# A fifth weight buffer, one head added straight out of PSUM, and the last chunks stored over two queues

### What does this kernel compute?

```python
feat_proj = (feats @ fc_w + fc_b).reshape(bs, n, HEADS, dim).transpose(0, 2, 1, 3)
q = feat_proj @ q_w + q_b
k = feat_proj @ k_w + k_b
logits = q + jnp.swapaxes(k, -1, -2)
masked = logits + (1.0 - adj_mat[:, None]) * NEG
masked = jax.nn.leaky_relu(masked, negative_slope=0.01)
attn = jax.nn.softmax(masked, axis=-1)
out = (attn @ feat_proj).transpose(0, 2, 1, 3).reshape(bs, n, HEADS * dim)
out = jax.nn.sigmoid(out @ fp_w + fp_b + feats)
x = _layernorm(x + out)
```

### What was edited?

The weights get a fifth buffer. Up to head 5 of the first batch they are made three heads ahead; in the step of head 5 two heads of weights are made, and from then on they are made four heads ahead. In the last batch the inversion of the row sums moves to the end of its step, as in the other batches. Head 6 of the last batch isn't scaled by ACT into z any more: DVE multiplies it by the inverse sums and adds it to acc in four instructions that read PSUM. The last two chunks, stored in one DMA from SP's queue before, are stored by two: chunk 3 from SP's queue, chunk 2 from ACT's.

```diff
-    NP = 4
-    AHEAD = 3
+    NP = 5
+    AHEAD = 4
+    STEADY = 5
+    DIRECT = H - 2
...
-            for half in range(2):
-                sp.wait_ge(s_res_h, half + 1)
-                if half == 1:
-                    sp.wait_ge(s_res_v, 1)
-                sp.dma_start(out_v[LAST][:, 2 * half:2 * half + 2, :],
-                             result[LAST % 2][:, 2 * half:2 * half + 2, :]).then_inc(s_out[LAST % 2], 16)
+            sp.wait_ge(s_res_h, 1)
+            sp.dma_start(out_v[LAST][:, 0:2, :], result[LAST % 2][:, 0:2, :]).then_inc(s_out[LAST % 2], 16)
+            sp.wait_ge(s_res_v, 1)
+            sp.dma_start(out_v[LAST][:, 3, :], result[LAST % 2][:, 3, :]).then_inc(s_out[LAST % 2], 16)
             sp.wait_ge(s_out[0], 16 * (BATCHES // 2))
             sp.wait_ge(s_out[1], 16 * (BATCHES // 2 + 1))
+            sp.wait_ge(s_out_act, 16)
...
-                    if not (b == LAST and h == H - 1):
+                    if not (b == LAST and h >= DIRECT):
                         scale_head(b, h)
...
                 a.then_inc(s_res_h, 1)
+            act.wait_ge(s_res_h, 2)
+            act.dma_start(out_v[LAST][:, 2, :], result[LAST % 2][:, 2, :]).then_inc(s_out_act, 16)
...
+            def add_direct():
+                dve.wait_ge(s_sum, 2 * (H * LAST + DIRECT) + 2)
+                dve.wait_ge(s_acc, acc_steps(LAST, DIRECT) - 1)
+                for ic in range(NC):
+                    a = dve.scalar_tensor_tensor(out=acc[LAST % 2][:, ic, :],
+                                                 in0=head_out(DIRECT, slice(0, D))[:, ic // 2, ic % 2, :],
+                                                 scalar=row_inv[DIRECT % 2][:, ic:ic + 1], in1=acc[LAST % 2][:, ic, :],
+                                                 op0=ALU.mult, op1=ALU.add)
+                a.then_inc(s_acc, 1)
...
-            for h in range(AHEAD):
+            for h in range(AHEAD - 1):
                 weights(0, h)
...
-                    if first or (b == LAST and h < H - 1):
+                    if first:
                         invert_sums(b, h)
-                    if h + AHEAD < H:
-                        weights(b, h + AHEAD)
-                    elif b < LAST:
-                        weights(b + 1, h + AHEAD - H)
-                    if h > 0:
+
+                    n = H * b + h
+                    if n <= STEADY:
+                        weights((n + AHEAD - 1) // H, (n + AHEAD - 1) % H)
+                    if n >= STEADY and n + AHEAD < H * BATCHES:
+                        weights((n + AHEAD) // H, (n + AHEAD) % H)
+                    if b == LAST and h - 1 == DIRECT:
+                        pass
+                    elif h > 0:
                         add_head(b, h - 1)
...
-                    if b < LAST and not first:
+                    if not first and n < H * BATCHES - 1:
                         invert_sums(b, h)
+                    if b == LAST and h == DIRECT:
+                        add_direct()
...
-                    dve.wait_ge(s_z, H * BATCHES - 1)
+                    dve.wait_ge(s_z, H * LAST + DIRECT)
```

More of the change, by code:

```diff
@@ L132, in graph_attention_resnorm @@
         s_out = [sem(f"out_stored{n}") for n in range(2)]
+        s_out_act = sem("last_out_chunk_stored")
         s_warm = sem("ones_ready")
```

### Where does the old version spend its time?

How to read it: one execution, slowest core, us unless ns; L and a number is a source line. 1 busy time by engine, 2 the same in 40 slices (tenths; PEclk the granted TensorE clock), 3 DMA queues, 4 the chain that set the end, 5 groups by cost and what they waited for, 6 DMA issues and landing times.

```text
span 600.9 us, 12216 instructions
## 1 busy us (share of the span) xinstructions
PE 591.0 (98%) x4468; PEld 518.0 (86%) x4468; DVE 536.9 (89%) x1201; ACT 327.8 (55%) x1146; POOL 62.3 (10%) x69
## 2 busy tenths in 40 slices
PE   9999999999999999999999999999999999999994
PEld 5688979889898898989889898898989889898994
DVE  3996998989989899898989989899898989989696
ACT  2476357562655637655563645666465563655533
POOL 5301020110202002020100202002020200100001
PEclk9999999999999999999999999999999999999998
DMA  5936334053263412434044342402434042050001
GB/s 148 257 126 264 53 71 159 18 91 121 54 228 54 143 34 54 158 63 168 17 95 171 52 158 49 165 34 54 159 53 159 24 101 96 10 159 1 19 2 35
DMA packets 34203, 58.25 MB, mean 97 GB/s; under 512 B 1736, under 2 KB 26712, under 8 KB 32096
## 3 DMA queue, kind: packets, MB, share of 16 engines
q1 hardware_dynamic: 24672, 47.34, 22.8%
q0 software_dynamic: 8896, 9.45, 10.4%
q10 hardware_dynamic: 576, 0.69, 0.3%
HBM read 60.59 MB, written 5.27 MB: 110 GB/s over the span
## 4 chain that ended last, share of the span: by engine, by line
PE 98%; DVE 1%; ACT 0%; issue 0%; POOL 0%; POOLq 0%; DVEq 0%
PE ps_head L613 76%; PE ps_proj L608 19%; PE ps_rows L554 1%; PE ps_misc L511 1%; PE ps_proj L520 0%; PE ps_head L528 0%; PE ps_misc L585 0%; PE ps_misc L593 0%; DVE acc L910 0%; DVE acc L815 0%; ACT G L410 0%; PE ps_misc L545 0%; PE ps_rows L540 0%; PE ps_rows L545 0%; POOL rstd L356 0%
## 5 line engine op out<-in xcount | busy, mean ns | idle before, releaser
L613 PEld LDWEIGHTS ps_head<-G,W 128*128 128x128 f32 x4096 | 468.3, 192 | 35.0 <-issue 33.8
L613 PE MATMUL ps_head<-G,W 128*128 128x129 f32 x4096 | 470.8, 275 | 0.6 <-ACT G L410 0.6
L778 DVE SCALAR_TENSOR_TENSOR W<-C_bc,cols,adj 128x512 f32<-128x512 f32 x480 | 339.0, 768 | 0.1
L420 ACT ACTIVATE z<-ps_head,row_inv 128x128 f32<-128x128 f32 x508 | 144.9, 369 | 250.9 <-DVE row_inv L796 250.9
L410 ACT ACTIVATE G<-ps_proj,cols 128x128 f32<-128x128 f32 x480 | 130.8, 408 | 0.0
L608 PE MATMUL ps_proj<-V,xT 128*128 128x512 f32 x256 | 121.7, 596 | 0.0
L807 DVE TENSOR_TENSOR acc<-z,acc 128x512 f32<-128x512 f32 x111 | 75.9, 684 | 0.1
L608 PEld LDWEIGHTS ps_proj<-V,xT 128*128 128x128 f32 x256 | 43.4, 191 | 32.2 <-issue 30.3
L346 POOL TENSOR_TENSOR rstd<-var_eps,small 128x4 f32<-128x4 f32 x15 | 15.5, 1031 | 478.0 <-DVE var_eps L838 478.0
L793 DVE TENSOR_SCALAR row_sum<-ps_head 128x4 f32<-128x4 f32 x127 | 20.0, 157 | 39.6 <-PE ps_head L613 39.3
L796 DVE RECIPROCAL row_inv<-row_sum 128x4 f32<-128x4 f32 x127 | 22.6, 178 | 4.4
(11 more groups left out here) (82 smaller groups left out, 105.9 us busy)
## 6 DMA issues: line engine op xcount, KB each, us to landing
C_bc<-rows_dram SPq DMA_DIRECT2D x15, 1536.0 KB, 8.5
adj<-in_adjT POOLq DMA_DIRECT2D x16, 512.0 KB, 5.8
C_bc<-rows_dram SPq DMA_DIRECT2D x15, 512.0 KB, 5.1
x_in<-in_x SPq DMA_DIRECT2D x16, 256.0 KB, 2.8
out<-result SPq DMA_DIRECT2D x15, 256.0 KB, 2.4
xT<-in_xT SPq DMA_DIRECT2D x3, 1024.0 KB, 10.6
C_bc<-first_dram SPq DMA_DIRECT2D x1, 1024.0 KB, 8.0
rows_dram<-rows SPq DMA_DIRECT2D x4, 256.0 KB
```

What stands on the lines that cost most here:

```text
L420: a = act.activation(z[h % 2][:, ic, :], head_out(h, slice(0, D))[:, ic // 2, ic % 2, :], ACT.Copy, scale=row_inv[h % 2][:, ic:ic + 1])
L613: return pe.matmul(ps_head[n % 2][:, ic // 2, o:o + COLS], W[n % NP][:, jc, ic * P:(ic + 1) * P], G[(n // H) % 2][:, jc, n % H, :], start= ...
L778: dve.scalar_tensor_tensor(out=W[n % NP][:, jc, :], in0=C, scalar=t_cols[:, jc, h:h + 1], in1=adj[b % 3][:, jc, :], op0=ALU.max, op1=ALU.m ...
```

### What were the times without the change?

| | |
|---|---|
| time, median of 3 runs | 602.29 us (601.53 to 602.42) |
| profiled execution: its own time, its span | 602.71 us, 600.9 us |
| PE busy | 591.0 us, 98% |
| DVE busy | 536.9 us, 89% |
| ACT busy | 327.8 us, 55% |
| granted TensorE clock, mean | 0.997 |
| store of one batch's output, issue to landing | 2.4 us |

### Faster or slower?

The edit hardly moved the run time (-0.18%).

| | before | after |
|---|---|---|
| time, median of 15 runs each | 602.49 us (601.53 to 603.36) | 601.28 us (600.54 to 602.42) |
| ratio, 95% interval | | 0.9982 (0.9975 to 0.9989) |
| profiled execution: its own time, its span | 602.71, 600.9 us | 601.91, 600.1 us |

The kernel became 0.18% faster. By the ratio that is 1.08 us of 602.5 us, with an interval from 0.7 to 1.5 us; the two medians differ by 1.21 us and the spans of the profiled executions by 0.8 us.

What follows compares the result with a forecast made beforehand. PE was taken to bound the kernel up to the last head (busy 591.0 of 600.9 us). An earlier last-head take-up, 0.95 us, plus the split store, 0.15 us, gave 1.1 us: 601.2 us predicted, range 600.5 to 602.1 us.

Steps and rivals of the forecast that it cites:

- the sum: Forecast gain at the end of the kernel: 0.95 us plus 0.15 us, 1.1 us in all.
- its first term: In the last batch, DVE takes up the first half of the last head about 0.95 us earlier.
- its second: At the final store, half as much ships behind ACT's last result, saving perhaps 0.15 us.
- PE bounds the kernel up to the last head, and a fifth buffer brings the steady part nothing: Fifteen batches ahead of the last: PE busy 591.0 of 600.9 us, so no gain from the buffer.
- The two heads of weights made in one step in the first batch are absorbed: Head 5, first batch: doubled weights fall into steps in which PE also projects, and should cost nothing.
- One head of weights moves into DVE's 3.20 us of idle time, so DVE reaches heads 4 to 6 earlier: Last batch, before head 0's sums: 2.71 us of weights fill idle time; heads 4 to 6 come some microseconds earlier.
- PE's wait of 0.16 us for z goes: Before the last head of the last batch, PE's 0.16 us wait for z disappears.
- The direct add of head 6 costs DVE about twice 0.62 us: Last batch: DVE's direct add takes about twice 0.62 us and ends about 590.6 us.
- The last head's first half is in PSUM before DVE takes it up, and can be taken up about 0.95 us earlier: Last batch: in PSUM with drain near 590.9 us, taken up at 591.85 us before; about 0.95 us earlier now.
- The second half follows 2.02 us behind, and the tail moves with it: Last head: second half's sums near 592.9 us, and the chain up to ACT's last result moves too.
- The split store saves perhaps 0.15 us: End of the kernel: half as much is shipped behind ACT's last result, perhaps 0.15 us less.
- Danger: inversions behind weights and statistics make z late and stall PE: Last batch: some 0.4 us of slack at head 5; otherwise about 603.7 us; chance of slower by over 0.2% 0.06.

### Why the prediction held in time, and which steps of it missed

The kernel became 0.18% faster (602.49 to 601.28 us; 1.08 us by the ratio), where 1.1 us was predicted. The main cause: in the last batch the inversions moved to the end of their steps, so that head 5's add and the mean's no longer stand behind DVE's wait for head 6, in front of the last head. The direct add and the fifth buffer add to this; without the new order the two together gained nothing. Taking up a head means here that DVE begins to read its row sums out of PSUM. Counted from the take-up of batch 14's last head, which waits for PE in every kernel, DVE took up the last head's first half after 27.87 us before and after 26.80 us now, and the whole tail behind it moved along (36.92 to 35.93 us to the end). With the inversions of the last batch put back ahead of the weights and all else of the change left in, the kernel took 1.0008 (0.9999 to 1.0017) of the time before, and the take-up came after 28.30 us. The new order alone on the kernel before gave 27.58 us, 0.29 of the 1.07 us.

That the sum came out so close is partly luck: its first term was 0.12 us too small and its second 0.15 us too large. The moment of the last head's take-up was forecast from when PE would have it, and that held; what frees DVE by then was laid to the wrong part of the change.

- *PE bounds the kernel up to the last head, and a fifth buffer brings the steady part nothing.* Held. With the fifth buffer and weights four heads ahead put alone into the kernel before, the ratio was 0.9996 (0.9987 to 1.0005) and the distance to the end 36.91 against 36.92 us.
- *The two heads of weights made in one step in the first batch are absorbed.* Held as far as the runs show: with the buffer alone, which has the doubled step too, no time was lost, and no wait of PE for weights or z appears in the trace.
- *One head of weights moves into DVE's 3.20 us of idle time, so DVE reaches heads 4 to 6 earlier.* The idle time was filled, but this is the step that missed in its mechanism. First, the new order fills it and not the buffer: with five buffers and the old order the 3.20 us of idle stayed; with four buffers and the new order alone they were gone. Second, DVE took up head 4 by 0.88 us and head 5 by 1.90 us earlier, but head 6 not at all: 25.01 us behind the take-up of batch 14's last head before and after. It was not late there in the kernel before, which waited 0.33 us for PE. What shrank is the stretch from head 6's take-up to the last head's, from 2.86 to 1.79 us. The prediction named the new order only as a danger and left out that it takes head 5's add (0.68 us) and the mean's (1.14 us) from behind the wait for head 6. The order alone brings the stretch to 2.19 us, and the direct add takes off 0.40 us more. With the fifth buffer alone the wait for head 6 only grew to 2.53 us, and the stretch stayed at 2.85 us.
- *PE's wait of 0.16 us for z goes.* Held, and worth nothing by itself: with the fifth buffer alone it went as well, with no gain in time, as DVE's work ended last. The sum rightly took its gain from DVE and not from this wait.
- *The direct add of head 6 costs DVE about twice 0.62 us.* Measured 1.13 us for its four instructions. It replaces an add of 0.69 us and, on the path, ACT's scaling of 1.14 us. With head 6 scaled by ACT again the take-up came 0.40 us later. In the old order the direct add harms instead: 28.30 us with it, 27.86 us in the kernel that has the old order and the fifth buffer alone. There ACT scales head 6 while DVE still runs the adds of head 5 and of the mean, so its 1.14 us cost nothing, and the direct add only makes DVE's last step longer. The Trainium skill, "VectorE: DVE Perf Modes", section "The TRN2 errata — SBUF-src ops pay a fixed extra latency per instruction", says that many small tiles pay this latency each, where one large tile pays it once. The trace agrees for operands in SBUF: the mean's add takes 1.14 us for four instructions of 128 columns, and one instruction of the same kind with 512 columns 0.69 us. The direct add reads one operand from PSUM and one from SBUF, and took about the same, 1.13 us.
- *The last head's first half is in PSUM before DVE takes it up, and can be taken up about 0.95 us earlier.* Held: 1.07 us in the traces counted as above. The new limit is PE, for which DVE now waits 0.25 us there.
- *The second half follows 2.02 us behind, and the tail moves with it.* Held to the hundredth: 592.99 less 590.97 us is 2.02 us.
- *The split store saves perhaps 0.15 us.* This is the term of the sum that missed; no row stood behind it. With one store for the last two chunks again the kernel took 0.9980 of before, against 0.9982 with the split, and from the start of ACT's last result to the end of the span it took 2.81 us, against 2.87 us with the split. Landing takes 1.8 us for 64 KB as for 128 KB, so halving the bytes brings it no sooner. The Trainium skill, "DMA: Bandwidth & Descriptors", under "Issuing engines are not separate DMA queues", says that DMAs issued from several engines run on the same 16 DMA engines and save only the time to issue them. The traces agree that little can be had from a second queue, and here not even the issue was done sooner: SP's took 0.47 us beside ACT's and 0.37 us alone, and the last issue ended 0.88 us behind the start of ACT's last result with two queues, 0.89 us with one.
- *Danger: inversions behind weights and statistics make z late and stall PE.* It did not come with five buffers. z of head 3, the one that came closest, was ready at 581.45 us. The sums of head 4 were due at about 582.04 us, one head of 3.57 us ahead of those of head 5 at 585.61, and PE wants the buffer for the next head about 0.23 us ahead of such a row (in the kernel before it began to wait at 588.76 us, and the row stood at 588.99). That leaves some 0.4 us of slack, an estimate, as was predicted. With four buffers and the new order PE does wait, at head 6, for 0.16 to 0.17 us. That is no more than it waited before, at the last head.

How the gain divides depends on the order of adding. One way, by the distance to the end: the new order alone 0.34 us; with the direct add and the split store 0.74 us (the kernel with four buffers); with the fifth buffer 0.99 us. Taken back one at a time from the full change, order costs 1.46 us, direct add 0.37 us, buffer 0.25 us, split store -0.06 us. The spans are given to 0.1 us and there is one trace for each kernel, so the smaller of these are good to 0.1 us at best. The timed ratios are too wide to tell these parts from each other, except for the old order. The parts need each other: the direct add pays only where DVE would else wait for ACT's scaling, and the buffer only together with the new order, where it lets DVE take up head 6 at 25.01 instead of 25.4 us. The direct add was not tried by itself on the kernel before, so its effect there stays open; with the old order and five buffers it costs 0.44 us of take-up.

### What carries over to other kernels?

Before an in-order engine waits for the bottleneck's last results, look for work in its program behind that wait that is already ready, and put it ahead. Idle time before such a wait can be the sign (3.20 us here at the first head of the last batch), and a further buffer alone did not remove it. But the wait need not be long: in the kernel before it was only 0.33 us at head 6, and what cost time was the 2.86 us of work behind it. Moving a step off a second engine onto the engine that sets the end helps only where that engine would else wait for the second one. Splitting a last store doesn't pay when its landing time doesn't depend on its size (1.8 us here for 64 KB and for 128 KB).

### What did the runs show of the hardware that was not expected?

The start of the program varies more than this change is worth. The take-up of batch 14's last head, which none of the changes should move, lay between 562.73 us and 565.52 us in the traces of the eight kernels, and in the same two traces the same matmuls of the first batch stood at 29.34 and 32.05 us already. The latest one is the kernel with four buffers and the other parts of the change. The windows of PE of that execution (length, busy, granted clock, DMA share, GB/s) show why in part:

```profile
12.00:14.00 2.00, 2.00 (x5) 1.00 0.16 23
14.00:16.00 2.00, 2.00 (x6) 0.67 0.94 211
16.00:18.00 2.00, 2.00 (x6) 0.50 0.97 317
```

The granted clock fell from the upper level (2.4 GHz) to the lower (1.2 GHz) and stood at 0.50 from 16 to 18 us. PE had been busy for all of the window from 12 to 14 us; so it had in the kernel with the whole change, where the clock was 1.00 from 10 to 20 us. What made the clock fall isn't shown. The matmuls from 13.83 to 19.45 us took 5.62 us, and the same ones took 3.99 us with the whole change (14.64 to 18.63 us), so the low clock cost some 1.6 us. A difference of 1 us between two spans can therefore stem from the start alone. A row late in the trace that the change doesn't move tells it from a gain at the end.
